# The rows of the softmax shift on two DMA queues, and another order on SyncE's queue

**Profile.** The page is one execution under the profiler, slowest core; times in us unless marked ns, Lnnn a source line. Parts: engine busy times, 40 slices in busy tenths (PEclk is TensorE's granted clock), DMA queues, the critical chain, the costliest instruction groups (busy, mean ns, idle before and its releaser), DMA issues.

```text
span 863.4 us, 17376 instructions
## 1 busy us (share of the span) xinstructions
PE 803.9 (93%) x6456; PEld 651.3 (75%) x6456; DVE 556.1 (64%) x1569; ACT 427.1 (49%) x922; POOL 340.9 (39%) x255
## 2 busy tenths in 40 slices
PE   5779799989898989999999999999999999989696
PEld 5777597878786868787877877878878788667475
DVE  5447254656474838577858659668487586596654
ACT  5234424544544454547465465465455653545451
POOL 6411101101101030303658365384474573755853
PEclk9889889999999989999999999999999999999999
DMA  8853724754626364445342343133331412301010
GB/s 269 237 162 122 181 86 108 200 141 121 172 91 168 102 187 144 134 150 132 105 113 85 98 97 125 45 102 119 92 103 63 125 50 74 95 1 34 1 31 16
DMA packets 102116, 96.71 MB, mean 112 GB/s; under 512 B 10152, under 2 KB 102032, under 8 KB 102032
## 3 DMA queue, kind: packets, MB, share of 16 engines
q1 hardware_dynamic: 100976, 94.61, 39.4%
q10 hardware_dynamic: 1056, 0.98, 0.4%
HBM read 57.71 MB, written 36.70 MB: 109 GB/s over the span
## 4 chain that ended last, share of the span: by engine, by line
PE 68%; DVE 11%; issue 5%; DMA 5%; SPq 5%; ACT 4%; POOL 2%; ACTq 0%; POOLq 0%; DVEq 0%
PE pB L348 20%; PE pB L464 10%; PE pB L427 7%; PE pB L450 7%; PE pB L546 4%; PE pPV L491 3%; PE pPV L486 3%; PE pPV L496 3%; DVE m_sb L974 3%; SPq L1294 2%; PE pB L505 2%; DMA QP<-mlo 2%; PE pPV L482 2%; DMA KP<-k0d 2%; POOL Y L1198 2%
## 5 line engine op out<-in xcount | busy, mean ns | idle before, releaser
L1198 POOL TENSOR_TENSOR Y<-P,wv 128x512 f32<-128x512 f32 x120 | 153.8, 1298 | 205.0 <-ACT P L778 204.8
L989 DVE TENSOR_TENSOR Y<-pB,Y 128x512 f32<-128x512 f32 x160 | 108.9, 686 | 95.9 <-PE pB L464 70.8
L427 PE MATMUL pB<-KP,QP 96*128 96x256 f32 x640 | 133.0, 293 | 12.3 <-DMA KP<-k0d 11.1
L450 PE MATMUL pB<-QP,KP 100*128 100x512 f32 x320 | 115.2, 437 | 22.2 <-DMA QP<-mlo 19.0
L427 PEld LDWEIGHTS pB<-KP,QP 96*128 96x128 f32 x640 | 109.7, 195 | 26.7 <-DMA KP<-k0d 6.2
L974 DVE TENSOR_REDUCE m_sb<-pB 128x2 f32<-128x504 f32 x160 | 108.0, 676 | 12.5 <-PE pB L427 10.3
L778 ACT ACTIVATE P<-pB 128x512 f32<-128x512 f32 x160 | 86.2, 594 | 48.2 <-PE pB L450 48.2
L691 ACT ACTIVATE Vs<-pPV 128x512 f32<-128x512 f32 (+1 forms) x80 | 39.3, 491 | 126.2 <-PE pPV L486 93.6
L1175 POOL TENSOR_TENSOR klo<-xin,khi 128x256 fp32r<-128x256 f32 x18 | 13.1, 747 | 223.4 <-ACT khi L691 223.4
L778 ACT ACTIVATE P<-pB,ln 128x512 f32<-128x512 f32 x160 | 101.1, 691 | 0.0
L768 ACT ACTIVATE wv<-pB 128x512 fp32r<-128x512 f32 x120 | 66.5, 590 | 56.4 <-PE pB L450 49.8
(11 more groups left out here) (174 smaller groups left out, 1687.0 us busy)
## 6 DMA issues: line engine op xcount, KB each, us to landing
QP<-q0d SPq DMA_DIRECT2D x64, 192.0 KB, 3.6
KP<-k0d SPq DMA_DIRECT2D x64, 192.0 KB, 4.0
c_sb<-in_cT SPq DMA_DIRECT2D x16, 512.0 KB, 4.8
q0d<-qhi SPq DMA_DIRECT2D x32, 256.0 KB, 2.5
k0d<-khi SPq DMA_DIRECT2D x30, 256.0 KB, 2.5
q0d<-qlo SPq DMA_DIRECT2D x16, 256.0 KB, 2.8
k0d<-klo SPq DMA_DIRECT2D x15, 256.0 KB, 2.8
QP<-q1d SPq DMA_DIRECT2D x32, 96.0 KB, 3.7
```

The costliest lines, as they stand in the source:

```text
L427: made = mm(bank[:, sc * S:sc * S + S], QP[i][0:KROWS, j, a, sc * 128:sc * 128 + 128], KP[i][0:KROWS, j, :], start=True, stop=True)
L450: mm(bank[:, :], KP[i][0:QROWS, j, ch * 128:ch * 128 + 128], QP[i][0:QROWS, j, :, :].rearrange("p a s -> p (a s)"), start=True, stop=True) ...
L989: tt(Y[:, p, dst, :], bank_of["gp", q, dst][:, :], Y[:, p, dst, :], MUL).then_inc(dv_y, 1)
L1198: tt(Y[:, p, ch, :], P[:, p, ch, :], PH[q % HR][ch].bitcast(F32), SUB).then_inc(po_y, 1)
```

**Starting point.**

| what | value |
|---|---|
| time, median of 3 runs | 870.98 us |
| profiled execution: time / span | 865.24 us / 863.4 us |
| mean granted TensorE clock | 0.972 of full speed |
| PE busy | 803.9 us (93%) |
| DVE busy | 556.1 us (64%) |
| ACT busy | 427.1 us (49%) |
| POOL busy | 340.9 us (39%) |
| chain that ended last | PE 68%, DVE 11%, issue 5%, DMA 5%, SPq 5% |
| SyncE's transfer queue (q1) | 94.61 MB, 39.4% of 16 engines |
| ScalarE's transfer queue (q10) | 0.98 MB, 0.4% |

**Computes.**

```python
# layer 0: tokens 0..76 are text, 77..255 are image; layer 1: 0..251 text, 252..255 image
q = split_heads(x @ Wq.T, 20)
k, v = split_heads(text @ Wk.T, 20), split_heads(text @ Wv.T, 20)
k_ip, v_ip = split_heads(ip @ Wk_ip.T, 20), split_heads(ip @ Wv_ip.T, 20)
out = merge(softmax(q k^T / 4) v) + merge(softmax(q k_ip^T / 4) v_ip)
x = out @ Wo.T + bo + x
# layer 1 does the same with its own weights; its image scores get 0.5 * the cosine
# of (text probabilities @ text) and the image tokens added before their softmax,
# and the image probabilities are multiplied by a mask per position
```

**Modification.** The function that issues the shift rows, `rows_out`, takes the engine and the list of rows. For the units of layer 0 ScalarE issues the two high rows, right behind the instruction that writes `mhi`, and SyncE issues the two low ones. In layer 1 SyncE issues both rows as before. On SyncE's queue the load of the first part of the query pack moves from slot 5 to slot 3, that of the second part from slot 6 to slot 8 (between the two key loads that stand there), and the two stores of the previous unit's result in layer 0 move from slots 4 and 5 to the end of slot 9. The stores of layer 1's results stay where they were, in slots 5 and 6.

```diff
+        ROWS_HI, ROWS_LO = [(96, mhi, 0), (98, mhi, H)], [(97, mlo, 0), (99, mlo, H)]
+        ROWS_ONE = [(96, mhi, 0), (97, mlo, 0)]
+
+        def rows_out(engine, dma, u, rows):
+            i = u % 2
+            if u >= 2:
+                engine.wait_ge(pe_sc, 2 * (u - 1) * NP)
+            engine.wait_ge(po_set, 2 + i)
+            if u in (B, B + 1):
+                engine.wait_ge(po_big, u - B + 1)
+            for r, tile, h0 in rows:
+                engine.wait_ge(ac_sr, u + 1)
+                if tile is mlo:
+                    engine.wait_ge(dv_sr, u + 1)
+                dma(QP[i][r:r + 1, :, :, :].bitcast(F32), tile[h0:h0 + H, :].bitcast(F32)).then_inc(l_m[i], 16)
...
                 copy(mhi[0:R, :], bank_of["sr", u][0:R, 0:S]).then_inc(ac_sr, 1)
+                if u < B:
+                    rows_out(ac, nc.scalar.dma_start, u, ROWS_HI)
...
             def shift_rows(u):
-                i = u % 2
-                if u >= 2:
-                    sp.wait_ge(pe_sc, 2 * (u - 1) * NP)
-                sp.wait_ge(po_set, 2 + i)
-                if u in (B, B + 1):
-                    sp.wait_ge(po_big, u - B + 1)
-                rows = [(96, mhi, 0), (98, mhi, H), (97, mlo, 0), (99, mlo, H)] if u < B else [(96, mhi, 0), (97, mlo, 0)]
-                for r, tile, h0 in rows:
-                    sp.wait_ge(ac_sr, u + 1)
-                    if tile is mlo:
-                        sp.wait_ge(dv_sr, u + 1)
-                    dma(QP[i][r:r + 1, :, :, :].bitcast(F32), tile[h0:h0 + H, :].bitcast(F32)).then_inc(l_m[i], 16)
+                rows_out(sp, dma, u, ROWS_LO if u < B else ROWS_ONE)
...
-                        elif what == "op":
+                        elif what == "op" and u > B:
                             result(*a)
...
                     if u + 2 < U:
-                        for m in {5: (0,), 6: (1,), 9: (2,)}.get(j, ()):
-                            load_queries(sp, dma, u + 2, m)
-                        for m in {8: (0, 1), 9: (2,)}.get(j, ()):
-                            load_keys(sp, dma, u + 2, m)
+                        if j == 3:
+                            load_queries(sp, dma, u + 2, 0)
+                        if j == 8:
+                            load_keys(sp, dma, u + 2, 0)
+                            load_queries(sp, dma, u + 2, 1)
+                            load_keys(sp, dma, u + 2, 1)
+                        if j == NP - 1:
+                            load_queries(sp, dma, u + 2, 2)
+                            load_keys(sp, dma, u + 2, 2)
+                    if 1 <= u <= B and j == NP - 1:
+                        for part in range(2):
+                            result(u - 1, part)
```

**Estimate beforehand.** The prediction took TensorE as the bound, with only its layer 0 waits to win: rows 11.5 us plus key loads 3 us, less 2 us for ScalarE's issuing, 12.5 us less, giving 858.5 us, between 850 and 868.

**Outcome.** The kernel now needs 2.6% less time.

The changed kernel took 846.59 us, the median of 6 runs (841.78 to 848.12), beside 869.20 us for the kernel before (6 runs, 865.27 to 871.85). The ratio is 0.9736, with a 95% interval of 0.9703 to 0.9770: 22.6 us or 2.6% faster. The forecast was 858.5 us, between 850 and 868 us, so the time fell out of the range on the fast side.

What follows compares the result with a forecast made beforehand.

Steps and rivals of the forecast that it cites:

- What bounds the kernel: TensorE bounds it; in layer 0 only its waits for shift rows (19.0 us) and key packs (11.1 us) can be won.
- the row term: At layer 0 unit boundaries the last shift row leaves 1.65 us earlier, at 7 of 8: 11.5 us of 19.0 gained.
- The moved result stores gain nothing themselves: On SyncE's queue in layer 0, moving the result stores gains nothing itself, since nobody needs them soon.
- The cost on ScalarE: ScalarE spends 1.6 us per unit issuing rows ahead of exponentials; 2 us charged in all.
- The rival of the forecast: ScalarE's issuing delays exponentials, 13 us, rows give back only 7: 877 us; slower by over 1% had chance 0.06.
- The key loads: Behind the rows on SyncE, they move up as much; 3 us more gained from TensorE's key pack waits.

**Why the prediction was wrong.**

**What bounds the kernel: right in the main.** The forecast put the gain into two waits of TensorE in layer 0, those for the shift rows and for the key packs, and into nothing else. Most of it came from there: TensorE's wait for the shift rows fell from 19.0 to 4.7 us, and layer 1 changed by only 0.5 us. But 5.5 of the 20.05 us that layer 0 lost are busy time of TensorE, not waits.

**The main cause was misread: the landing, not the issue.** The forecast priced the change by how much earlier the last row is issued, 1.65 us at each of 7 unit boundaries, 11.5 us in all, as if the landing followed at a fixed distance. At the boundary looked at, after unit 4, the issue did move by 1.4 us (from 4.69 to 3.27 us after the transposes of the maxima began). But that was not mainly what TensorE had waited for. With the split of the rows over two queues alone, which gives the same early issue, the kernel was only 5.7 us faster, and in its profiled execution the waits at the 7 later boundaries fell from 13.9 to only 11.0 us. With the new order on SyncE alone, all four rows still issued one by one by SyncE, it was 20.1 us faster of the 22.6; with nothing but the query loads moved it was 19.1 us faster. The main cause of the gain is the query loads: four transfers of 192 KB had gone out just ahead of rows of 20 KB, and no longer do. When they were put back there, with the rows issued at exactly the same time (0.82 us after the transposes), the kernel was only 1.4% faster than before in place of 2.4%; the rows landed 3.2 us after the last issue in place of at most 1.95 us, and TensorE stood still for 1.03 us again. The forecast had noticed that the loads were gone from there, and used it only for when SyncE is free; their effect on the landing had no term. So the row term, 11.5 us, measured 14.3 us, which left only 0.2 us outside the first unit. That it came out near its size is luck: the earlier issue alone, on which it rested, made the kernel 5.7 us faster.

**The slow matmuls behind a stall had no term.** TensorE was busy 5.5 us less over layer 0 for the same matmuls, 4.2 us of it in two units whose granted clock rose from 0.96 and 0.92 to 1.00; the cause of the other 1.3 us is open. In the kernel before, the 5.11 us behind the stall of 3.32 us were granted a clock of 0.50. When spare matmuls filled most of the stalls of two units, their clock stayed at 1.00, and the two took 83.52 us in place of 86.01 us although they did more work; over the whole kernel that gain did not show (867.23 us beside 868.26 us). The busy time is the larger part of what the forecast missed: 5.5 of 7.5 us, with the profiles' 20.05 us against its 12.5 us.

**"The moved result stores gain nothing themselves": wrong for the stores by themselves.** Nobody needs the results early, but SyncE spent 1.4 us on issuing their stores ahead of the query loads and rows. Moved alone, the result stores made the kernel 11.0 us faster: the last query load ahead of the rows was issued 0.72 us after the transposes in place of 1.49 us, and the first scores came 1.27 us sooner. The gain does not add to that of the loads: the loads moved alone gave 19.1 us, both 20.1 us. On top of the moved loads the stores gave 1.0 us, which is within the noise.

**The cost on ScalarE, 2 us: at most 0.5 us of it is seen.** ScalarE issues for 1.5 us ahead of its exponentials, and TensorE was busy for 37.47 us of 37.47 us from the transposes ahead of unit 4 to those ahead of unit 5, with such issues at its start. The one place where a cost may show is in unit 6, where TensorE waits 1.21 us for ScalarE's `Vs`, and 0.68 us when SyncE issues all rows in the new order. The rival of the forecast, 877 us by late exponentials, fell with it.

**The key loads, 3 us: too much.** The waits for key packs fell from 11.1 to 10.5 us. Two long ones remain, 6.9 us at the start and 3.6 us early in the second unit, and the change did not shorten them. Without the one at the start, they fell from 5.1 to 3.6 us, so 1.5 us was gained. That key loads leave sooner behind fewer rows was right: with the new order and all four rows on SyncE these waits were 13.2 us, 2.7 us more than with the rows split.

The sum shows how the errors lay. The forecast was 11.5 + 3 - 2 = 12.5 us. The trace has 14.5 us of idle time and 5.5 us of busy time in layer 0, 20.05 us, and the medians differ by 22.6 us. The idle time without the charge, 11.5 + 3 = 14.5 us, was met, but by one term too small and one too large, which is luck; the busy time, which had no term, and the 2 us charged for ScalarE made the difference to 20.05 us.

**What to carry to other kernels.**

A small transfer that the bottleneck waits for is priced by what was issued ahead of it on its queue, not only by its own issue: move the large loads behind it, or so far ahead that they are done, before splitting it over queues. A store that nobody needs soon can still cost, if it is issued ahead of large loads that in turn stand ahead of a transfer that somebody does need. And a stall of TensorE of some microseconds is worth more than its length, since the matmuls behind it may run at half the clock; read the busy time and granted clock of the stretch behind it, and add that to the price as an uncertain term.

**What the runs showed of the hardware that was not expected.**

At the boundary after unit 4 the rows of 20 KB landed at most 1.95 us after their last issue when no load went out just ahead, and 3.1 to 4.6 us after it behind 768 KB of loads; over the boundaries after units 0 to 5 of the four kernels with the loads ahead, the first scores came 2.6 to 5.4 us after it. In the kernel with the split alone the issue was 1.43 us earlier than before (3.26 in place of 4.69 us after the transposes) and the landing 0.96 us longer (4.62 in place of 3.66 us), so two thirds of the gain were taken back. Whether this is the order on one queue or the shared transfer engines was not tried: no run issued the loads from another queue than the rows.

The slow clock behind a stall is not the same in every execution. In the profiled runs the clock of a unit was 0.96 behind a stall of 1.74 us in one kernel and 1.00 behind one of 2.52 us in another; each such unit cost about 1.5 us more of busy time (39.2 to 39.3 us against 37.7 us), and the worst, with 0.92, about 3 us (40.69 us). Six executions of the kernel before spread over 6.6 us; that the clock makes this spread was not shown. In 26 further executions of it the mean granted clock lay between 0.963 and 0.972, and the fastest, 861.82 us, had the highest, but three at 0.963 took only 866.9 to 869.2 us. In the six of the changed kernel it lay between 0.972 and 0.978.
